# Moving the value product of a row-attention stage next to the scores

## Chip, core and metric

The kernel runs on one NeuronCore of a Trainium2 chip. The metric is the device time of one execution in microseconds; lower is better. TensorE (PE) does the matrix products into PSUM, VectorE (DVE), ScalarE (ACT) and GpSimd (POOL) do elementwise work, and SyncE (SP) issues all DMAs of this kernel.

## The reference, cut to what matters

```python
# first layer: attention along each row of a 64 x 64 image, 8 images, 128 channels
q = jnp.einsum('bchw,oc->bhwo', a, wq) + bq
k = jnp.einsum('bchw,oc->bhwo', a, wk) + bk
v = jnp.einsum('bchw,oc->bhwo', a, wv) + bv
scores = jnp.einsum('bhqc,bhkc->bhqk', q, k) * scale
attn = jax.nn.softmax(scores, axis=-1)
o = jnp.einsum('bhqk,bhkc->bhqc', attn, v)
x1 = a + jnp.transpose(o, (0, 3, 1, 2)) * Wp[0]
# second layer, on x1: a 1x1 projection to 384 channels (qkv), a 5x5 depthwise convolution of it,
# grouped 1x1 products, linear attention with a relu over both, a projection, batch norm, and x1 added
```

All is float32.

## The kernel before

After a short preparation of the weights there are three stages. The first, `phase_a`, does the whole row attention and the first projection of the second layer. The second does the depthwise convolution and the grouped products, the third the linear attention and the output. They run one after the other; each engine's instructions of a stage are written out by hand, and each engine works through its own list in order, held by semaphores.

The first stage walks over 64 steps of 512 pixels (8 image rows), with 128 channels on the partitions. Four steps are a set, which is one turn of the loop; there are 16 sets. The work is a pipeline: the "slot" of step a does the first part of step a, the middle part of step a-1 (called b) and the last part of step a-2 (called c).

Queries and keys are folded into one product, y = (wk^T wq)-weighted x, made in three products of split operands (`x_hi`, `x_lo`: L344 to L346), copied out with a bias by ACT (L445). In a slot PE does in this order: y of step a; the value product of step a (L353), for which x is the stationary operand, 64 pixels at a time, so that the two results of a pair go to partitions 0 to 63 and 64 to 127, that is to two column halves of the array; the transposes of the probabilities of step b (L362), with all 128 columns; the first half of the projections of step c (`project(c, jc, 0)`, L331 to L333), two groups of three products into two PSUM banks; the scores of step a (L375), in the same two column halves as the value product; the output product of step b (L385), in two row halves; the products of keys and values of the second layer (L397); and the second half of the projections (`project(c, jc, 2)`).

DVE does in a slot: the copy of the values out of PSUM (`v_tok`, L520); the copies of the projection with index 1 (`tile_out`, L420, L510, L423); the row maximum (L525) and its subtraction (L529); x1 of step b (L536); the row sum, its reciprocal and the probabilities of step a (L540, L542, L546); and the copies of the projection with index 3. ACT does: the copy of y (L445); the copy of the transposed probabilities (L450); `x_hi` of step a+1 (L435); the copies of the projection with index 0; the exponential (L459); the upper half of x1 (L465); and the copies of the projection with index 2. So the two PSUM banks of the projections (`ps_qkv`) are emptied by ACT (0, 2) and DVE (1, 3), and PE waits for each bank (`even_out`, `odd_out`) before it fills it again. POOL makes the lower halves of x and x1 (L486, L495).

SP stores x1 of step a-2 (L288) and loads x of step a+2 (L106) once x1 of step a-2 is done. In the third slot of a set it also waits until all projections of the set before are copied into `stage`, and stores them, 3 MB in one DMA (L123, called from L295). All of these go through SP's one queue, in order.

Of the kernel before, what the change touches and what calls it, by code (L numbers as in the profile page):

```python
# [34 lines left out]
B, C, H, W = 8, 128, 64, 64  # L35
P = 128
TOK = H * W
ROWS = P // W
# [7 lines left out]
SETS = TILES // SET_TILES  # L46
# [36 lines left out]
def back(it, j, lag, unroll):  # L83

    return it - (lag - j + unroll - 1) // unroll, (j - lag) % unroll


def within(i, n):

    return not isinstance(i, int) or 0 <= i < n  # L90


def past(n, least):

    return not isinstance(n, int) or n >= least
# [136 lines left out]
def phase_a(nc, args, keep, raw_dram, x1_dram):  # L232
    with ExitStack() as ctx:
        def sb(name, shape, dtype=F32):
            return ctx.enter_context(nc.sbuf_tensor(name, shape, dtype))

        def bank(name, shape):
            return ctx.enter_context(nc.psum_tensor(name, shape, F32))

        def sem(name):  # L240
            return ctx.enter_context(nc.semaphore(name))

        x_in, x1 = keep["x_in"], sb("x1", [P, UNROLL, STEP])
# [12 lines left out]
        ps_y, ps_v = bank("ps_y", [P, STEP]), bank("ps_v", [P, STEP_TILES, C])  # L256
# [7 lines left out]
        x_loaded = keep["x_loaded"]  # L264
# [6 lines left out]
        v_mm, v_out = sem("v_mm"), sem("v_out")  # L271
# [4 lines left out]
        qkv_mm, even_out, odd_out = sem("qkv_mm"), sem("even_out"), sem("odd_out")  # L276
# [43 lines left out]
        @block.tensor  # L320
        def _(pe):
            ident = keep["consts"][:, IDENT:IDENT + P]

            def project(c, jc, t):

                for i in range(2):

                    if past(2 * c + t // 2, 1):
                        pe.wait_ge(odd_out if i else even_out, 2 * c + t // 2)
                    at = slice((t + i) * P, (t + i + 1) * P)  # L330
                    pe.matmul(ps_qkv[i][:, 0:QKV], x1_hi[:, jc % 2, at], keep["wqkv_hi"][:], start=True, stop=False)  # L331
                    pe.matmul(ps_qkv[i][:, 0:QKV], x1_hi[:, jc % 2, at], keep["wqkv_lo"][:], start=False, stop=False)
                    pe.matmul(ps_qkv[i][:, 0:QKV], x1_lo[:, jc % 2, at], keep["wqkv_hi"][:], start=False, stop=True).then_inc(qkv_mm, 1)  # L333

            def slot(it, j):
                a = UNROLL * it + j
                (ib, jb), (ic, jc), (ik, jk) = (back(it, j, lag, UNROLL) for lag in (1, 2, 3))
                b, c = a - 1, a - 2
                if within(it, SETS):

                    pe.wait_ge(x_lo_done, a + 1)
                    if past(a, 1):
                        pe.wait_ge(y_out, a)
                    pe.matmul(ps_y[:], keep["wqk_hi"][:], x_hi[:, j % 2, :], start=True, stop=False)  # L344
                    pe.matmul(ps_y[:], keep["wqk_lo"][:], x_hi[:, j % 2, :], start=False, stop=False)
                    pe.matmul(ps_y[:], keep["wqk_hi"][:], x_lo[:, j % 2, :], start=False, stop=True).then_inc(y_mm, 1)  # L346
                    pe.wait_ge(x_loaded[j], 16 * (it + 1))
                    if past(a, 1):
                        pe.wait_ge(v_out, a)

                    for i in range(2 * ROWS):
                        for h in range(2):
                            mm = pe.matmul(ps_v[h * W:(h + 1) * W, i, :], x_in[:, j, (2 * ROWS * h + i) * W:(2 * ROWS * h + i + 1) * W],  # L353
                                           keep["wv_t"][:], start=True, stop=True)
                    mm.then_inc(v_mm, 1)
                if within(ib, SETS):
                    pe.wait_ge(probs_done, b + 1)
                    if past(b, 1):
                        pe.wait_ge(pt_out, b)
                        pe.wait_ge(x1_done, b)  # L360
                    for t in range(2):
                        mm = pe.transpose(ps_pt[:, t, :], probs[:, jb % 2, t].rearrange("p h k -> p (h k)"), ident)  # L362
                    mm.then_inc(pt_mm, 1)
                if within(ic, SETS):
                    pe.wait_ge(x1_lo_done, c + 1)
                    project(c, jc, 0)
                if within(it, SETS):
                    pe.wait_ge(y_out, a + 1)
                    if past(a, 1):
                        pe.wait_ge(probs_done, a)  # L370

                    for t in range(STEP_TILES):
                        for r in range(ROWS):
                            at = t * P + r * W
                            mm = pe.matmul(ps_s[r * W:(r + 1) * W, t, 0:W], y[:, j % 2, at:at + W],  # L375
                                           x_in[:, j, at:at + W], start=True, stop=True)
                    mm.then_inc(s_mm, 1)
                if within(ib, SETS):
                    pe.wait_ge(pt_out, b + 1)
                    pe.wait_ge(v_out, b + 1)  # L380
                    for t in range(2):
                        for r in range(ROWS):
                            for h in range(2):
                                half, at = slice(h * W, (h + 1) * W), t * P + r * W
                                mm = pe.matmul(ps_o[:, h, at:at + W], v_tok[half, jb % 2, ROWS * t + r, :],  # L385
                                               probs_t[half, t, r * W:(r + 1) * W], start=True, stop=True)
                    mm.then_inc(o_mm, 1)
                if within(ik, SETS):

                    pe.wait_ge(even_out, 2 * c)  # L390
                    pe.wait_ge(odd_out, 2 * c)
                    if jk == 0 and past(ik, 1):
                        pe.wait_ge(kv_out, ik)
                    for t in range(STEP_TILES):
                        for g in range(QUADS):
                            rows = slice(g * QUADRANT, (g + 1) * QUADRANT)
                            mm = pe.matmul(ps_kv[rows, 0:KVQ], k1[:, jk % 2, t, rows], v1[:, jk % 2, t, g, :],  # L397
                                           start=jk == 0 and t == 0, stop=jk == UNROLL - 1 and t == STEP_TILES - 1)
                    mm.then_inc(kv_mm, 1)
                if within(ic, SETS):  # L400
                    project(c, jc, 2)

            for j in range(UNROLL):
                slot(0, j)
            with pe.Fori(1, SETS) as it:
                for j in range(UNROLL):
                    slot(it, j)
            for j in range(3):
                slot(SETS, j)

        def tile_out(eng, copy, relu, c, ic, jc, t, done):

            eng.wait_ge(qkv_mm, STEP_TILES * c + t + 1)
            if t < 2 and past(c, 2):
                eng.wait_ge(kv_mm, c - 1)
            if t < 2 and jc == 0 and past(ic, 2):
                eng.wait_ge(raw_stored, 16 * (ic - 1))
            src = ps_qkv[t % 2]
            at = ic % 2 * STAGE
            copy(stage[:, bass.ds(at, STAGE)].rearrange("p (g t d) -> p g t d", g=GROUPS, d=D)[:, :, STEP_TILES * jc + t, :],  # L420
                 src[:, 0:QKV].rearrange("p (g d) -> p g d", d=D))
            relu(k1[:, jc % 2, t, :], src[:, C:2 * C])
            copy(v1[:, jc % 2, t, :, 0:QUADRANT], src[:, 2 * C:3 * C].rearrange("p (g e) -> p g e", e=QUADRANT)).then_inc(done, 1)  # L423
# [84 lines left out]
        def _(dve):  # L508
# [3 lines left out]
            def slot(it, j):  # L512
                a = UNROLL * it + j
                (ib, jb), (ic, jc), (ik, jk) = (back(it, j, lag, UNROLL) for lag in (1, 2, 3))
                b, c = a - 1, a - 2
                if within(it, SETS):
                    dve.wait_ge(v_mm, a + 1)
                    if past(a, 2):
                        dve.wait_ge(o_mm, a - 1)
                    dve.tensor_copy(v_tok[:, j % 2], ps_v[:]).then_inc(v_out, 1)  # L520
                if within(ic, SETS):
                    tile_out(dve, dve.tensor_copy, relu, c, ic, jc, 1, odd_out)
                if within(it, SETS):
                    dve.wait_ge(s_mm, a + 1)
                    dve.tensor_reduce(row_max[:], ps_s[:, :, 0:W], AX.X, ALU.max).then_inc(max_done, 1)  # L525
# [35 lines left out]
            for j in range(UNROLL):  # L561
                slot(0, j)
            with dve.Fori(1, SETS) as it:
                for j in range(UNROLL):
                    slot(it, j)
# [766 lines left out]
```

## Time and profile before

| what | value |
|---|---|
| time, median of 3 runs | 1499.79 us (1498.54 to 1503.43) |
| the profiled execution: its time | 1496.38 us |
| the profiled execution: span of the trace | 1494.5 us |
| granted clock of TensorE, mean over the span | 0.987 |
| PE busy | 1411.2 us, 94% of the span |
| DVE busy | 1234.5 us, 83% |
| ACT busy | 954.4 us, 64% |

The span runs from the first to the last instruction of one profiled execution; the rows further down are from it. Times in rows are microseconds from the start of the span. A matmul's start is recorded, its end is modelled, and consecutive matmuls overlap; so distances are taken from start to start.

### The profile page before, as it was taken

How to read it: one execution, taken by the hardware profiler on the slowest of the kernel's cores; microseconds unless marked ns; L12 is line 12 of the kernel's file. 1: busy time of each engine (PE TensorE's matmuls, PEld its weight loads, DVE VectorE, ACT ScalarE, POOL GpSimd, SP SyncE). 2: the span in 40 equal slices, each digit the busy share in tenths (PEclk: the TensorE clock that was granted, in tenths of full speed). 3: DMA queues.
4: the chain of work that ended last, by engine and by line, in shares of the span. 5: the costliest groups of instructions: out<-in, count | busy, mean ns of one | idle time of the engine just before them, and what ended most of it. 6: DMA issues, size and time to landing. Idle time of an engine off the chain costs nothing. (4 is left out here: it accounts for less than half of the span.)

```text
span 1494.5 us, 39625 instructions
## 1 busy us (share of the span) xinstructions
PE 1411.2 (94%) x13559; PEld 1285.7 (86%) x13559; DVE 1234.5 (83%) x2416; ACT 954.4 (64%) x1671; POOL 487.9 (33%) x375
## 2 busy tenths in 40 slices
PE   5999999999977999999999999999999899999998
PEld 4888888888867999888899988899998799999997
DVE  4777777777768999999999999999997666767665
ACT  3666666666656767766676776666674466666664
POOL 3343334343330111111011111001110477777775
PEclk8999999999998999999999999999999899999999
DMA  5557576676749766677866667786662455555552
GB/s 128 171 180 226 173 226 191 209 210 186 224 147 273 195 165 170 164 187 194 205 163 161 166 166 191 193 204 161 160 163 64 143 165 157 163 156 160 165 156 72
DMA packets 265758, 259.78 MB, mean 174 GB/s; under 512 B 13440, under 2 KB 226688, under 8 KB 259584
## 3 DMA queue, kind: packets, MB, share of 16 engines
q1 hardware_dynamic: 265728, 259.40, 63.3%
q8 instruction: 16, 0.26, 0.1%
q14 instruction: 14, 0.11, 0.0%
HBM read 158.69 MB, written 100.66 MB: 174 GB/s over the span
## 5 line engine op out<-in xcount | busy, mean ns | idle before, releaser
L726 PE MATMUL ps_dw<-raw_hi,hankel_hi 128*128 128x256 f32 x1152 | 347.9, 302 | 23.4 <-DVE raw_lo L891 10.3
L728 PE MATMUL ps_dw<-raw_hi,hankel_lo 128*128 128x256 f32 x1152 | 331.9, 288 | 0.0
L727 PE MATMUL ps_dw<-raw_lo,hankel_hi 128*128 128x256 f32 x1152 | 331.6, 288 | 0.0
L726 PEld LDWEIGHTS ps_dw<-raw_hi,hankel_hi 128*128 128x128 f32 x1152 | 220.5, 191 | 32.9 <-issue 32.9
L891 DVE TENSOR_TENSOR raw_lo<-raw_stage,raw_hi 128x256 fp32r<-128x256 f32 x384 | 234.2, 657 | 11.7 <-ACT raw_hi L829 6.8
L829 ACT CAST raw_hi<-raw_stage 128x512 fp32r<-128x512 f32 x192 | 228.4, 1190 | 9.0 <-DMA raw_stage<-raw_qkv 9.0
L727 PEld LDWEIGHTS ps_dw<-raw_lo,hankel_hi 128*128 128x128 f32 x1152 | 220.6, 192 | 0.0
L728 PEld LDWEIGHTS ps_dw<-raw_hi,hankel_lo 128*128 128x128 f32 x1152 | 220.3, 191 | 0.0
L887 DVE TENSOR_TENSOR hankel_lo<-hankel,hankel_hi 128x768 fp32r<-128x768 f32 x192 | 186.4, 971 | 8.2 <-ACT hankel_hi L824 8.0
L1173 POOL TENSOR_TENSOR att_t_lo<-att_t,att_t_hi 128x1024 fp32r<-128x1024 f32 x64 | 151.3, 2364 | 87.8 <-ACT att_t_hi L1146 87.8
L824 ACT CAST hankel_hi<-hankel 128x768 fp32r<-128x768 f32 x192 | 161.3, 841 | 5.0 <-DVE dw_v L961 4.1
L1141 ACT COPY att_t<-ps_t 128x512 f32<-128x512 f32 x128 | 68.9, 590 | 113.4 <-PE ps_t L1101 113.4
L688 POOL TENSOR_TENSOR hankel<-hankel,consts 128x192 f32<-128x192 f32 x48 | 39.8, 830 | 282.9 <-DMA hankel<-in_taps 276.4
L486 POOL TENSOR_TENSOR x_lo<-x_in,x_hi 128x512 fp32r<-128x512 f32 x64 | 81.6, 1274 | 148.5 <-ACT x_hi L435 148.5
L495 POOL TENSOR_TENSOR x_lo<-x,x_hi 128x512 fp32r<-128x512 f32 x64 | 82.2, 1284 | 118.3 <-ACT x_hi L465 118.3
L420 DVE COPY raw_stage<-ps_qkv 128x384 f32 (+1 forms) x128 | 70.8, 553 | 59.2 <-PE ps_qkv L333 58.8
L1092 PE MATMUL ps_n<-kv_and_ksum,q 128*128 (+1 forms) x512 | 105.8, 289 | 2.0 <-DVE kv_and_ksum L1238 1.0
L1092 PE MATMUL ps_n<-kv_and_ksum,raw_stage 128*128 (+1 forms) x512 | 105.6, 289 | 0.0
L837 ACT CAST dw_t_hi<-ps_tr 128x512 fp32r<-128x512 f32 x64 | 37.4, 584 | 105.7 <-PE ps_tr L745 105.7
L331 PE MATMUL ps_qkv<-wqkv_hi,x_hi 128*128 128x384 f32 x256 | 99.1, 387 | 4.1 <-ACT v L423 2.3
L1216 DVE TENSOR_TENSOR att<-ps_n,den_inv 128x256 f32<-128x256 f32 x256 | 90.8, 418 | 2.9
L1092 PEld LDWEIGHTS ps_n<-kv_and_ksum,q 128*128 128x128 f32 x512 | 84.8, 192 | 9.3 <-issue 2.1
(146 smaller groups left out, 3415.3 us busy)
## 6 DMA issues: line engine op xcount, KB each, us to landing
raw_stage<-raw_qkv SPq DMA_DIRECT2D x48, 1024.0 KB, 8.6
raw_qkv<-raw_stage SPq DMA_DIRECT2D x15, 3072.0 KB, 12.7
hankel<-in_taps SPq DMA_DIRECT2D x96, 292.0 KB, 5.7
hankel<-in_taps SPq DMA_DIRECT2D x96, 290.0 KB, 6.5
x_in<-in_x SPq DMA_DIRECT2D x64, 256.0 KB, 3.6
x_steps<-x SPq DMA_DIRECT2D x64, 256.0 KB, 2.7
q_aggregated<-raw_stage SPq DMA_DIRECT2D x256, 64.0 KB, 2.0
raw_stage<-q_aggregated SPq DMA_DIRECT2D x64, 256.0 KB, 3.3
```

The source lines that it names most:

```text
L331: pe.matmul(ps_qkv[i][:, 0:QKV], x1_hi[:, jc % 2, at], keep["wqkv_hi"][:], start=True, stop=False)
L495: pool.tensor_tensor(x1_lo[:, jb % 2, :], x1[:, jb, :], x1_hi[:, jb % 2, :].bitcast(F32), ALU.subtract).then_inc(x1_lo_done, 1)
L726: pe.matmul(out, hankel_hi[k][:, c, at], raw_hi[k][:, c, :, tiles], start=m == 0, stop=False)
L727: pe.matmul(out, hankel_hi[k][:, c, at], raw_lo[k][:, c, :, tiles], start=False, stop=False)
L728: mm = pe.matmul(out, hankel_lo[k][:, c, at], raw_hi[k][:, c, :, tiles], start=False, stop=m == 2)
L824: act.copy(hankel_hi[k][:], hankel[s][:, 2 * k:2 * k + 2, :]).then_inc(taps_hi_done, 1)
L829: act.copy(raw_hi[k][:, :, :, 1:1 + BATCH_TILES], raw[s][:, :, 2 * k:2 * k + 2].rearrange("p (b t) c -> p c b t", b=B)).then_inc(raw_hi_do ...
L887: dve.tensor_tensor(hankel_lo[k][:], hankel[s][:, 2 * k:2 * k + 2, :], hankel_hi[k][:].bitcast(F32), ALU.subtract).then_inc(taps_lo_done, 1)
L891: sub = dve.tensor_tensor(raw_lo[k][:, c, :, 1:1 + BATCH_TILES], raw[s][:, :, 2 * k + c].rearrange("p (b t) -> p b t", b=B), raw_hi[k][:, ...
L1092: mm = pe.matmul(ps_n[:, t, s * NUM:(s + 1) * NUM], q, nums[:, s, bass.ds(bn_ * NUM, NUM)], start=True, stop=True)
L1173: pool.tensor_tensor(att_lo[:, jt % 2], att_t[:, jt % 2], att_hi[:, jt % 2].bitcast(F32), ALU.subtract).then_inc(att_lo_done, 1)
L1216: dve.tensor_tensor(att[:, jn % 2, t].rearrange("p s (h e) -> p s h e", e=D), src[:, t, :, 0:C].rearrange("p s (h e) -> p s h e", e=D), sp ...
```

## The change

On PE the value product of step a moves from behind y to a place behind the first half of the projections and ahead of the scores of the same step. On DVE its copy moves from ahead of the projection copies with index 1 to a place behind them. What is computed, every tile and every semaphore stay the same.

```diff
                     pe.matmul(ps_y[:], keep["wqk_hi"][:], x_lo[:, j % 2, :], start=False, stop=True).then_inc(y_mm, 1)
-                    pe.wait_ge(x_loaded[j], 16 * (it + 1))
-                    if past(a, 1):
-                        pe.wait_ge(v_out, a)
-
-                    for i in range(2 * ROWS):
-                        for h in range(2):
-                            mm = pe.matmul(ps_v[h * W:(h + 1) * W, i, :], x_in[:, j, (2 * ROWS * h + i) * W:(2 * ROWS * h + i + 1) * W],
-                                           keep["wv_t"][:], start=True, stop=True)
-                    mm.then_inc(v_mm, 1)
                 if within(ib, SETS):
                     pe.wait_ge(probs_done, b + 1)
...
                     project(c, jc, 0)
                 if within(it, SETS):
+                    pe.wait_ge(x_loaded[j], 16 * (it + 1))
+                    if past(a, 1):
+                        pe.wait_ge(v_out, a)
+
+                    for i in range(2 * ROWS):
+                        for h in range(2):
+                            mm = pe.matmul(ps_v[h * W:(h + 1) * W, i, :], x_in[:, j, (2 * ROWS * h + i) * W:(2 * ROWS * h + i + 1) * W],
+                                           keep["wv_t"][:], start=True, stop=True)
+                    mm.then_inc(v_mm, 1)
                     pe.wait_ge(y_out, a + 1)
...
+                if within(ic, SETS):
+                    tile_out(dve, dve.tensor_copy, relu, c, ic, jc, 1, odd_out)
                 if within(it, SETS):
                     dve.wait_ge(v_mm, a + 1)
                     if past(a, 2):
                         dve.wait_ge(o_mm, a - 1)
                     dve.tensor_copy(v_tok[:, j % 2], ps_v[:]).then_inc(v_out, 1)
-                if within(ic, SETS):
-                    tile_out(dve, dve.tensor_copy, relu, c, ic, jc, 1, odd_out)
```

## Rows read from the trace of the kernel before

**Rows 1.** The page, first part: TensorE's busy time, share of the span, instructions.

```profile
PE 1411.2 (94%) x13559; PEld 1285.7 (86%) x13559; DVE 1234.5 (83%) x2416; ACT 954.4 (64%) x1671; POOL 487.9 (33%) x375
```

**Rows 2.** Window's length; busy PE, weight loads, DVE, ACT, POOL; granted clock; DMA share, GB/s.

```profile
200.00:250.00 50.00, 49.76 (x768) 42.04 (x765) 37.70 (x104) 30.68 (x84) 19.45 (x16) 1.00 0.66 199
```

**Rows 3.** Timeline, PE, one slot: start, length, engine, line, names, form, count.

```profile
205.30 0.39 PE L344 MATMUL ps_y<-x_hi,wqk_hi 128*128 128x512 f32 x1
...
205.76 0.40 PE L346 MATMUL ps_y<-x_lo,wqk_hi 128*128 128x512 f32 x1
...
206.09 1.09 PE L353 MATMUL ps_v<-wv_t,x_in 128*64 128x128 f32 x16
...
207.11 0.44 PE L362 MATMUL ps_po<-consts,probs 128*128 128x128 f32 x2
...
207.31 0.42 PE L331 MATMUL ps_qkv<-wqkv_hi,x_hi 128*128 128x384 f32 x1
...
207.91 0.34 PE L331 MATMUL ps_qkv<-wqkv_hi,x_hi 128*128 128x384 f32 x1
...
208.52 0.69 PE L375 MATMUL ps_s<-x_in,y 128*64 128x64 f32 x16
...
209.13 1.11 PE L385 MATMUL ps_po<-probs_t,v_tok 64*128 64x64 f32 x16
...
210.56 0.44 PE L331 MATMUL ps_qkv<-wqkv_hi,x_hi 128*128 128x384 f32 x1
...
211.71 0.39 PE L344 MATMUL ps_y<-x_hi,wqk_hi 128*128 128x512 f32 x1
```

**Rows 4.** Timeline, DVE, the same slot; idle time before it in brackets.

```profile
207.23 0.69 DVE L520 COPY v_tok<-ps_v 128x512 f32<-128x512 f32 x1 [0.53 <-PE ps_v L353]
...
208.73 0.56 DVE L420 COPY raw_stage<-ps_qkv 128x384 f32 x1 [0.81 <-PE ps_qkv L333]
...
209.60 0.41 DVE L525 TENSOR_REDUCE row_max<-ps_s 128x4 f32<-128x256 f32 x1
...
210.45 0.75 DVE L536 SCALAR_TENSOR_TENSOR x<-ps_po,bv_scaled,x_in 128x512 f32<-128x512 f32 x1
...
211.78 0.42 DVE L546 TENSOR_TENSOR probs<-ps_s,row_inv 128x256 f32<-128x256 f32 x1
...
212.12 0.55 DVE L420 COPY raw_stage<-ps_qkv 128x384 f32 x1
...
212.78 0.28 DVE L423 COPY v<-ps_qkv 128x128 f32<-128x128 f32 x1
```

**Rows 5.** Timeline, SyncE's DMA issues; 15 stores of a set, first and last among these.

```profile
57.91 0.41 SPq L123 DMA_DIRECT2D raw_qkv<-raw_stage  x1
...
212.10 0.35 SPq L106 DMA_DIRECT2D x_in<-in_x  x1
213.45 0.39 SPq L123 DMA_DIRECT2D raw_qkv<-raw_stage  x1
217.78 5.15 SPq L288 DMA_DIRECT2D x_steps<-x  x1
223.17 1.03 SPq L106 DMA_DIRECT2D x_in<-in_x  x1
...
239.46 0.39 SPq L123 DMA_DIRECT2D raw_qkv<-raw_stage  x1
...
420.43 0.39 SPq L123 DMA_DIRECT2D raw_qkv<-raw_stage  x1
```

**Rows 6.** Timeline, ACT and PE, the slot with the late load.

```profile
228.76 0.62 ACT L435 CAST x_hi<-x_in 128x512 fp32r<-128x512 f32 x1 [1.52 <-DMA x_in<-in_x]
...
230.14 0.44 PE L331 MATMUL ps_qkv<-wqkv_hi,x_hi 128*128 128x384 f32 x1 [0.24 <-ACT v L423]
```

**Rows 7.** Waits, 60 to 425 us: who, for whom, us, times, longest.

```profile
ACT x_hi L435 <- DMA x_in<-in_x: 19.4, 14, 1.9
...
PE ps_qkv L331 <- ACT v L423: 2.3, 6, 0.6
```

## The prediction

> **What bounds the kernel now.** The page comes first [rows 1]: TensorE (PE) is busy 94% of the span. The change touches the first stage alone, the stretch to about 445 us, so the next view is the windows of that stage [rows 2]: PE busy 49.76 of 50 us at a granted clock of 1.00, VectorE (DVE) 37.70. Read alone, that says PE bounds the stage, and a saved PE gap is saved time. Whether that is so in every slot is the question, and three further views answer it.
>
> The timeline of one slot on PE [rows 3] gives the pieces: y at 205.30, value product 206.09, transposes 207.11, first projections 207.31, scores 208.52, output product 209.13, kv product, second projections 210.56, next y 211.71. A slot is 6.41 to 6.44 us; four slots (a set) are then 25.7 us. The SyncE timeline [rows 5] shows one store of 3 MB per set. The first goes out at 57.91, two in the middle at 213.45 and 239.46, the last of 15 at 420.43; from the first to the last are 14 sets in 362.52 us, so 25.89 us a set, more than the 25.7 of four PE slots. The difference is a wait. Behind the store the next small store occupies the SyncE queue for 5.15 us, where the load just ahead of the big one took 0.35, so the following x load leaves only at 223.17. ScalarE (ACT) gets that x at 228.76, 15.31 us after the store, and has waited 1.52 us for it [rows 6]. ACT then copies the first projection out of its PSUM bank, and PE, whose second projections need that bank, starts them only at 230.14, late by 0.24 us. The table of waits [rows 7] says that ACT waits for x 14 times, once a set, for 19.4 us in all, and that this reaches PE 6 times. So today a loop once per set lies level with PE's own work: store, x load behind it, x_hi on ACT, copy out, second projections, one more whole slot, last copy out, next store. Its length in the set shown is 15.31 + 1.38 (228.76 to 230.14) + 9.32 (230.14 to 239.46) = 26.01 us [rows 5, 6]. PE is full, but a store of 3 MB sets the pace in about half the sets, and PE has only some 0.2 us in hand in the other half. What the change is worth must be read from that loop, not from PE's busy share.
>
> **The change on PE.** The value product, 16 matmul instructions in two column halves, leaves its place between y and the transposes. From the start of y to the first projections are now 2.01 us [rows 3]. The three y products start 0.23 us apart, and transposes to projections takes 0.20. With nothing between, this is 3 x 0.23 + 0.20 = 0.89, so 1.12 us less. This assumes no gap between y and the transposes, both of which use all 128 columns, as none shows between transposes and projections, or between second projections and y. If a gap like the one ahead of the value product stays (206.09 - 205.76 - 0.23 = 0.10), it is 1.02.
>
> In its new place the product comes back ahead of the scores. The gap ahead of it is the one the scores pay today; then come 8 pairs. The row of 16 lasts 1.09 us, one matmul of it 0.28, so pairs follow at (1.09 - 0.28) / 7 = 0.116, a little high because the first pair's start is in it: 0.93 for eight, and I take 0.87, since the scores behind it no longer pay a first-pair start of their own, some 0.05. PE saves 1.12 - 0.87 = 0.25 us a slot, bounds 0.15 (the gap after y stays and 0.93 counts in part) and 0.31 (the transposes' own start vanishes too). Slot: 6.44 to about 6.19. No instruction and no DMA is added or removed; the queues of SyncE, ACT and GpSimd keep their order.
>
> **The change on DVE.** The copy of the value product (0.69 us) moves behind the first projection copy. Today it lies in a place where DVE would wait anyhow, as the idle 0.53 ahead of it and 0.81 behind it show [rows 4]; so there it is free. Now it stands between the projection copy and the row maximum and lengthens the chain from the projections to everything behind them: maximum, subtraction, x1, row sum, probabilities, second copy, store.
>
> Written from T, the start of the first projections [rows 3, 4]: projection copy at T + 1.42 (208.73 - 207.31), done at 2.29; value product at T + 1.20 (where the scores start today), its copy 1.14 later (207.23 - 206.09), so at 2.34, hardly later than DVE is free; row maximum at 3.03; x1 another 0.85 later, 3.88, for which the output product is ready at about 1.20 + 0.93 + 0.62 + 1.11 = 3.86; probabilities 1.33 after x1, 5.21; second copy 5.55, but its projections are ready only at about 2.75 + 1.43 + 0.60 + 0.82 = 5.60, so 5.60; the store 1.33 after that (212.12 to 213.45), 6.93. Today the store follows T by 6.14 (213.45 - 207.31).
>
> **The loop of a set after the change.** From late second projections to the next store: 1.15 to the next y (210.56 to 211.71), 0.89 to T, 6.9 to the store, 8.94 against 9.32 measured. The store, the x load behind it and ACT's 1.38 do not change, as the store still goes out about 1.35 us behind a load and the next load still queues behind it. So a set is shorter by 0.38, with bounds 0.2 (gap after y stays, copy 0.06 late) and 0.55. Against this four PE slots would be 24.8 us, about 0.7 less than the loop of 15.31 + 1.38 + 8.94 = 25.6; so the loop decides in every set, and most of the PE gain turns into a wait of PE for ACT.
>
> **Sum.** Ahead of the first store PE decides in four slots: 4 x 0.25, and the store stands 0.15 nearer to its slot's y: 1.15. Fourteen sets by 0.38: 5.3. Behind the last store no load is late: one slot by 0.25 and the shorter way through the last slot, 0.4: 0.65. Together 7.1 us. The later stages are untouched and start as much earlier. On the profiled execution (span 1494.5, its time 1496.38) this gives 1489.3. That execution is 3.4 under the median of the runs, 1499.79; there it is 1492.7, which is the forecast. The landing of x strays: ACT's wait is 1.4 us in the mean and 1.9 at most [rows 7], and 0.1 us on its mean over 14 sets is 1.4 us of time. With it and the bounds of the loop (0.2 to 0.55), this case reaches from 1488 to 1497.
>
> **Rivals.** *PE bounds the stage after all.* If the x load behind the store gains as much as PE does, or the landing is not tied to the store, each of 63 slots saves 0.25: 15.8 us, 1484. For it speaks a PE that is full in the windows [rows 2]; against it, that sets last longer than four slots [rows 3, 5] and that ACT waits for x in each. I give it 0.08. By the Trainium skill, TensorEngine Tiling (Array Packing), Key Properties, changing the tiling mode drains the engine; two changes of mode fewer a slot would by that rule be this gain in full. The 0.10 us ahead of the value product agrees with the rule; what the loop makes of the gain is a matter of these rows.
>
> *Nothing to be measured.* The loop shortens by 0.2 only, because the transposes keep a gap or find probabilities or x1 late, or x lands 0.2 us later in the mean because the loads come closer together: 14 x 0.2 and 1.8 for the two ends, at most 4 us, 1496 to 1500. The strays of the landing make this likely enough for 0.20.
>
> *DVE becomes the bound, and it is slower.* After the move DVE has no idle place left: 0.87 + 0.69 + 0.85 + 1.33 + 0.34 + 0.94 = 5.02 us of starts in one chain, and 0.82 from the second projection group to its copy (207.91 to 208.73), with some 0.05 for the way back to PE: 5.9 us [rows 3, 4]. That is below 6.19 today, but the probabilities must be done before the transposes, which now come 1.0 us earlier. From 0.55 us more per slot on it decides against the kernel before; at 0.65 more it is 6.55 a slot, 62 x 0.11 = 6.8 us slower, 1506.6. Against it stands the margin; 0.10. The same page of the Trainium skill, PSUM Bottleneck, warns that the copies out of PSUM may become the limit when TensorE gets faster; that would be this case, and DVE's 37.70 of 50 us agrees only that it is near.
>
> **Numbers.** The likeliest, 0.62, gives 1492.7. A measurement of this kernel tells about 0.3%, 4.5 us, from no change. Faster by over 0.3% (below 1495.3): the likeliest and the PE case, 0.70; within it 0.20; slower 0.10. The range leaves out the slower case and the PE case: 1485 to 1499.
>
> **What would show it.** In the profile of the changed kernel: y to first projections 0.9 us; no gap between the value product and the scores; DVE's value copy straight behind the first projection copy, without idle time; ACT's wait for x up from 1.4 to about 3 us a set (x_hi is asked for about a microsecond earlier in its slot, and slots are shorter); PE waiting for ACT ahead of the second projections once a set, some 0.7 us, 14 times; stores about 25.5 us apart. Stores at 24.8 apart would prove the PE case. Slots without a late load over 6.44 would prove the DVE case. A store-to-x_hi time of over 15.5 in the mean would make the forecast too low.

## The result, and the profile after

The changed kernel takes 1520.34 us (1519.37 to 1521.91) against 1499.23 us of the kernel before: a ratio of 1.0139, 95% interval 1.0126 to 1.0152. Some 21 us slower, where 7 us faster had been forecast. The profiled execution has a span of 1520.1 us, 25.6 more than before.

Where the time went can be read from the stores of a set. In SyncE's timeline of the changed kernel the first and the last of the 15 are these:

```profile
59.20 0.40 SPq L123 DMA_DIRECT2D raw_qkv<-raw_stage  x1
...
443.60 0.39 SPq L123 DMA_DIRECT2D raw_qkv<-raw_stage  x1
```

14 sets take 384.40 us, 27.46 each, against 25.89 before [rows 5]: 22 of the 25.6 us lie there, 1.3 ahead of the first store, and the rest behind the last. A slot is now 6.86 us in the mean. The window that answers to [rows 2] shows PE with 3 us less work in the same 50, at the same granted clock of 1.00:

```profile
200.00:250.00 50.00, 46.70 (x724) 40.65 (x723) 36.43 (x100) 29.12 (x80) 17.93 (x14) 1.00 0.62 185
```

PE's timeline of one slot answers to [rows 3]; the brackets name what PE waited for:

```profile
229.28 0.40 PE L344 MATMUL ps_y<-x_hi,wqk_hi 128*128 128x512 f32 x1
...
229.98 0.38 PE L353 MATMUL ps_po<-consts,probs 128*128 128x128 f32 x2
230.76 0.43 PE L331 MATMUL ps_qkv<-wqkv_hi,x_hi 128*128 128x384 f32 x1 [0.40 <-POOL x_lo L495]
...
231.99 1.09 PE L365 MATMUL ps_v<-wv_t,x_in 128*64 128x128 f32 x16
232.91 0.64 PE L375 MATMUL ps_s<-x_in,y 128*64 128x64 f32 x16
233.48 1.11 PE L385 MATMUL ps_po<-probs_t,v_tok 64*128 64x64 f32 x16
...
237.53 0.43 PE L331 MATMUL ps_qkv<-wqkv_hi,x_hi 128*128 128x384 f32 x1 [0.39 <-POOL x_lo L495]
```

The transposes follow y after 0.70 us, with no gap, and the scores follow the value product after 0.92: the two changes of tiling that were to go are gone. But the first projections start 1.48 us after y, not 0.9. They wait for POOL's `x1_lo` (L495), and the table of waits from 60 to 440 us shows this in every slot, while the late x loads, which reached PE 6 times before [rows 7], have left the rows of PE's matmuls:

```profile
PE ps_qkv L331 <- POOL x_lo L495: 26.4, 55, 0.6
...
ACT x_hi L435 <- DMA x_in<-in_x: 20.2, 14, 1.8
```

In each of the 53 slots between 60 and 430 us the first projections start 0.12 to 0.14 us after the end of the lower half.

What makes `x1_lo` late is seen in the timelines of DVE, ACT and POOL in the same slot. DVE's answers to [rows 4]; its idle time is all ahead of the projection copy now, and the value copy follows that copy at once:

```profile
232.21 0.56 DVE L420 COPY raw_stage<-ps_qkv 128x384 f32 x1 [1.57 <-PE ps_qkv L333]
...
233.13 0.69 DVE L522 COPY v_tok<-ps_v 128x512 f32<-128x512 f32 x1
233.74 0.41 DVE L525 TENSOR_REDUCE row_max<-ps_s 128x4 f32<-128x256 f32 x1
...
234.64 0.75 DVE L536 SCALAR_TENSOR_TENSOR x<-ps_po,bv_scaled,x_in 128x512 f32<-128x512 f32 x1
```

ACT makes the upper half of this x1:

```profile
235.42 0.62 ACT L465 CAST x_hi<-x 128x512 fp32r<-128x512 f32 x1 [0.39 <-DVE x L536]
```

and POOL the lower half, idle until then:

```profile
236.12 1.28 POOL L495 TENSOR_TENSOR x_lo<-x,x_hi 128x512 fp32r<-128x512 f32 x1 [3.11 <-ACT x_hi L465]
```

From start to start: first projections 230.76, their copy 1.45 later, value copy 0.92, row maximum 0.61, x1 0.90, upper half of x1 0.78, lower half 0.70, and 1.41 later the first projections of the next slot. That is 6.77 us and it closes on itself: each first projection depends, through DVE, ACT and POOL, on the one before. The same loop in the kernel before runs through [rows 3, 4] and two kinds of row that the prediction didn't look at, ACT's

```profile
211.24 0.62 ACT L465 CAST x_hi<-x 128x512 fp32r<-128x512 f32 x1 [0.34 <-DVE x L536]
```

and POOL's, from the timeline of the kernel before:

```profile
211.94 1.28 POOL L495 TENSOR_TENSOR x_lo<-x,x_hi 128x512 fp32r<-128x512 f32 x1 [2.11 <-ACT x_hi L465]
```

1.42 + 0.87 + 0.85 (projections, copy, maximum, x1 at 210.45), 0.79, 0.70, and 1.41 as above: 6.04 us, in a slot of 6.44. It had 0.4 us in hand: there the lower half ends 0.52 us ahead of the next first projections (the median of 56 slots), where 0.13 is enough in the changed kernel. The change put 0.61 us of value copy into it; the other 0.12 up to 6.77 are small differences in the same distances.

### The profile page after: what moved, and what is told of

Its sections match the earlier page's. It is cut to its first block and busy times, and to the rows that moved or that the text cites. A ratio compares the mean times of both kernels' runs of the same rounds, so it can differ in the third digit from the quotient of the medians.

```text
span 1520.1 us, 39625 instructions
## 1 busy us (share of the span) xinstructions
PE 1410.2 (93%) x13559; PEld 1296.2 (85%) x13559; DVE 1236.1 (81%) x2416; ACT 952.5 (63%) x1671; POOL 484.7 (32%) x375
## 5 line engine op out<-in xcount | busy, mean ns | idle before, releaser
L495 POOL TENSOR_TENSOR x_lo<-x,x_hi 128x512 fp32r<-128x512 f32 x64 | 82.0, 1282 | 189.1 <-ACT x_hi L465 189.1
L459 ACT ACTIVATE ps_s<-shifted 128x256 f32<-128x256 f32 x64 | 24.8, 388 | 116.0 <-DVE shifted L529 116.0
```

Of the source, the lines that this page charges most:

```text
L495: pool.tensor_tensor(x1_lo[:, jb % 2, :], x1[:, jb, :], x1_hi[:, jb % 2, :].bitcast(F32), ALU.subtract).then_inc(x1_lo_done, 1)
```

## The experiments

Theory L says that this loop sets the slot. Theory D puts the cause on DVE's chain alone, theory S on the loads behind the store. All edits are in the first stage. Each ratio is to runs of the kernel before made alongside, whose medians were 1496.5 to 1499.4 us.

**The lower half of x1 in two pieces** (POOL; each half of the projections waits for its own).

```diff
-pool.tensor_tensor(x1_lo[:, jb % 2, :], x1[:, jb, :], x1_hi[:, jb % 2, :].bitcast(F32), ALU.subtract).then_inc(x1_lo_done, 1)
+for half in range(2):
+    at = slice(half * STEP // 2, (half + 1) * STEP // 2)
+    pool.tensor_tensor(x1_lo[:, jb % 2, at], x1[:, jb, at], x1_hi[:, jb % 2, at].bitcast(F32), ALU.subtract).then_inc(x1_lo_done, 1)
...
-pe.wait_ge(x1_lo_done, c + 1)         # ahead of project(c, jc, 0)
+pe.wait_ge(x1_lo_done, 2 * c + 1)     # ahead of project(c, jc, 0); 2 * c + 2 ahead of project(c, jc, 2)
```

> The changed kernel, but GpSimd makes the lower half of x1 in two pieces of 256 columns, and each half of the projections waits for its own piece only. Theory L (the new place of the first projections closes a loop over x1, its upper half on ACT, its lower half on GpSimd, and the next first projections, 6.8 us a slot, of which GpSimd's operation is 1.28): about 0.62 us a slot come off, 6.2 us a slot, 1490 to 1498 us. Theory D (the value copy in DVE's chain alone makes the slot long, GpSimd's being last is its consequence): no shorter than the chain of DVE, 1515 to 1521. Theory S (late x loads behind the store): 1520.

Measured: 1493.34 us, ratio to before 0.9965 (0.995 to 0.9979). Nothing in DVE's or PE's order differs from the changed kernel; 27 us came back from 0.6 us of POOL per slot. Theories D and S, which both said 1515 or more, fall. (Only the last of the three products of a group reads the lower half, L333; a wait placed there was not run.) Its waits from 60 to 420 us:

```profile
ACT x_hi L436 <- DMA x_in<-in_x: 35.2, 14, 3.1
...
PE ps_qkv L331 <- ACT v L424: 10.3, 14, 1.3
```

Its first and its last store in SyncE's timeline:

```profile
56.38 0.85 SPq L123 DMA_DIRECT2D raw_qkv<-raw_stage  x1
...
417.17 0.39 SPq L123 DMA_DIRECT2D raw_qkv<-raw_stage  x1
```

The loop over the store that the prediction described shows here: PE waits for ACT once a set, 14 times, 0.74 us each (0.7 was foretold), and ACT for x 2.5 us a set (about 3). But a set takes 25.77 us, where about 25.5 was foretold.

**The value copy behind x1**: with its waits, out of DVE's chain up to x1, and ahead of the row sum.

```diff
-dve.tensor_copy(v_tok[:, j % 2], ps_v[:]).then_inc(v_out, 1)
 dve.tensor_reduce(row_max[:], ps_s[:, :, 0:W], AX.X, ALU.max).then_inc(max_done, 1)
...
                                              op0=ALU.add, op1=ALU.add).then_inc(x1_done, 1)
+dve.tensor_copy(v_tok[:, j % 2], ps_v[:]).then_inc(v_out, 1)
```

> The changed kernel, but DVE's value copy stands behind x1 and no longer ahead of the row maximum. Theory L: x1 is held by the output product as well, which now follows the value product on PE and is ready no earlier than about 1.2 us after its start, so the loop keeps its 6.8 us: 1515 to 1525. Theory D: 0.6 us a slot come off, 1485 to 1497.

Measured: 1521.6 us, 1.0146 (1.0129 to 1.0163). With 0.6 us out of DVE's chain up to x1 nothing is gained. In its table of waits x1 now stands for the output product in each of 53 slots:

```profile
DVE x L531 <- PE ps_po L385: 12.8, 53, 0.3
```

The value product, ahead of the output product on PE, holds x1 as late as the value copy did: 3.91 us behind the first projections, 3.90 in the changed kernel (medians). The copy has not left DVE's list, though. It now stands ahead of the probabilities, and PE waits for these, ahead of the transposes, in 39 of the 53 slots. Whether they hold the slot instead is seen in the rows of POOL and PE:

```profile
201.48 1.29 POOL L495 TENSOR_TENSOR x_lo<-x,x_hi 128x512 fp32r<-128x512 f32 x1 [3.15 <-ACT x_hi L465]
...
202.40 0.44 PE L353 MATMUL ps_po<-consts,probs 128*128 128x128 f32 x2
202.90 0.44 PE L331 MATMUL ps_qkv<-wqkv_hi,x_hi 128*128 128x384 f32 x1
```

They do not: the projections stand 0.50 us behind the transposes, where 0.20 would do [rows 3], and 0.13 behind the end of the lower half; in all 53 slots that last distance is 0.12 to 0.14. The change lengthened the loop on two ways at once, and undoing this one alone is worth nothing.

**The DVE part alone**, PE's order as before.

```diff
+tile_out(dve, dve.tensor_copy, relu, c, ic, jc, 1, odd_out)
 dve.tensor_copy(v_tok[:, j % 2], ps_v[:]).then_inc(v_out, 1)
-tile_out(dve, dve.tensor_copy, relu, c, ic, jc, 1, odd_out)
```

> The kernel before, with the change on DVE alone: PE's order is the old one, the value copy stands behind the first projection copy. Theory L: the copy lengthens the same loop, now 1.42 + 0.87 + 0.66 + 0.85 + 0.78 + 0.70 + 1.41 = 6.69 us against 6.44 of PE: slower, 1508 to 1517. A rival, that PE's order alone is the cause: 1497 to 1502.

Measured: 1509.32 us, 1.0068 (1.0051 to 1.0084). The first and the last store in its SyncE timeline:

```profile
57.88 0.41 SPq L123 DMA_DIRECT2D raw_qkv<-raw_stage  x1
...
431.24 0.39 SPq L123 DMA_DIRECT2D raw_qkv<-raw_stage  x1
```

26.67 us a set is 6.67 a slot; the expected loop was 6.69. Nothing of PE's order is different here. Its table of waits does not name POOL for PE, but the rows of a slot show the lower half as the last to arrive, 0.13 us ahead of the projections, which stand 0.35 behind the transposes:

```profile
203.40 1.28 POOL L495 TENSOR_TENSOR x_lo<-x,x_hi 128x512 fp32r<-128x512 f32 x1 [2.91 <-ACT x_hi L465]
...
204.46 0.44 PE L362 MATMUL ps_po<-consts,probs 128*128 128x128 f32 x2
204.81 0.44 PE L331 MATMUL ps_qkv<-wqkv_hi,x_hi 128*128 128x384 f32 x1
```

That distance is 0.12 to 0.14 in 51 of the 55 slots between 60 and 430 us, so the loop alone does it. It also shows that the DVE part by itself costs about half of the 21 us.

**The PE part alone**, DVE's order as before.

```diff
+dve.tensor_copy(v_tok[:, j % 2], ps_v[:]).then_inc(v_out, 1)
 tile_out(dve, dve.tensor_copy, relu, c, ic, jc, 1, odd_out)
-dve.tensor_copy(v_tok[:, j % 2], ps_v[:]).then_inc(v_out, 1)
```

> The change on PE alone: the value product stands next to the scores, DVE copies the values ahead of the first projection copy, as before. Theory L: DVE now waits for the value product before it copies the projection, so x1 comes about 0.9 us later in the loop, 7.6 us a slot, 1555 to 1580 us. A rival, that the output product holds x1 and DVE's order plays no part: 1518 to 1523.

Measured: 1563.62 us, 1.0439 (1.0422 to 1.0457), as expected. In its table of waits DVE stands for the value product in each slot, with the projection copy behind it:

```profile
DVE v_tok L520 <- PE ps_v L365: 126.7, 48, 2.8
...
PE ps_qkv L331 <- POOL x_lo L495: 28.4, 48, 0.6
```

**The halving in the old order.** The two edits of the first experiment, made to the kernel before.

> The kernel before, with GpSimd's lower half of x1 in two pieces and each half of the projections waiting for its own. Theory L: in the old order the whole lower half is ready about 0.47 us before the first projections start, so the halving buys nothing: 1496 to 1502. A rival, that halving helps by itself in any order, 6 us or more (as from 1499 to 1493): below 1494.

Measured: 1496.72 us, 0.9998 (0.9988 to 1.0007). The halving is no gain of its own; it pays only where the loop binds.

**The lower half of x1 made twice in the old order.** It measures what the loop had in hand before.

```diff
+pool.tensor_tensor(x1_lo[:, jb % 2, :], x1[:, jb, :], x1_hi[:, jb % 2, :].bitcast(F32), ALU.subtract).then_inc(lo_first, 1)
+pool.wait_ge(lo_first, a)
 pool.tensor_tensor(x1_lo[:, jb % 2, :], x1[:, jb, :], x1_hi[:, jb % 2, :].bitcast(F32), ALU.subtract).then_inc(x1_lo_done, 1)
```

> The kernel before, with GpSimd making the lower half of x1 twice, the second on top of the first; PE's and DVE's order are the old ones. It measures how much the loop over x1 has in hand in the old order. Theory L: the lower half is ready 0.47 us before the first projections start, a way of 0.14 us to PE included 0.33, so of the added 1.28 us some 0.95 come through, 7.4 us a slot: 62 x 0.95 = 59 us, 1545 to 1560. A rival, that GpSimd's work is hidden in the old order (33% busy) and waits of PE on it come from the new order alone: 1495 to 1502.

Measured: 1559.45 us, 1.0421 (1.0402 to 1.044). PE's and POOL's rows in its timeline:

```profile
202.89 0.43 PE L331 MATMUL ps_qkv<-wqkv_hi,x_hi 128*128 128x384 f32 x1 [0.82 <-POOL x_lo L497]
...
207.53 1.29 POOL L495 TENSOR_TENSOR x_lo<-x,x_hi 128x512 fp32r<-128x512 f32 x1 [3.18 <-ACT x_hi L465]
208.90 1.26 POOL L497 TENSOR_TENSOR x_lo<-x,x_hi 128x512 fp32r<-128x512 f32 x1
...
210.30 0.43 PE L331 MATMUL ps_qkv<-wqkv_hi,x_hi 128*128 128x384 f32 x1 [0.74 <-POOL x_lo L497]
```

A slot is 7.41 us (202.89 to 210.30). The second operation starts 1.37 us after the first; 6.04 + 1.37 = 7.41. The loop read from the rows of before is thus measured, and so are the 0.4 us that it had in hand in an order in which POOL was busy a third of the time.

**The value product behind the output product**, the value copy behind x1; nothing halved.

```diff
-mm = pe.matmul(ps_v[h * W:(h + 1) * W, i, :], x_in[:, j, ...], keep["wv_t"][:], start=True, stop=True)
-mm.then_inc(v_mm, 1)
 pe.wait_ge(y_out, a + 1)
...
 mm.then_inc(o_mm, 1)
+mm = pe.matmul(ps_v[h * W:(h + 1) * W, i, :], x_in[:, j, ...], keep["wv_t"][:], start=True, stop=True)
+mm.then_inc(v_mm, 1)
```

> The changed kernel with the value product moved on, behind the output product, and DVE's value copy behind x1; nothing is halved. Theory L: the value product no longer stands ahead of the output product that x1 needs, so the loop is 1.42 + 0.87 + 0.45 + 0.45 + 0.78 + 0.70 + 1.41 = 6.1 us, below PE's own 6.3; sets near 25.5: 1488 to 1497 us. With vtok_late (1521.6), which differs in PE's order alone, it tells whether the place ahead of the output product is the second half of the cause. A rival, that the early first projections always wait for GpSimd: above 1510.

Measured: 1494.61 us, 0.9988 (0.9978 to 0.9997). Against the kernel with the late value copy (1.0146) PE's order alone is different, the value copy still stands ahead of the probabilities, and all of the loss is gone: the place ahead of the output product was the second half of the cause.

**The store on another queue, in the old order.** SyncE no longer issues it; ACT does, behind `x_hi`.

```diff
-store_raw(sp, keep, raw_dram, it - 1, 0, GROUPS, raw_stored)      # SyncE, third slot of a set
+store_raw(act, keep, raw_dram, it - 1, 0, GROUPS, raw_stored)     # ACT, the same slot, with the same waits
```

> The kernel before, with the 3 MB store issued from ACT's DMA queue. By the loop over the store of the prediction, a set falls from 25.89 us to PE's four slots, 25.75: 1.5 to 3 us less, 1496 to 1498. If PE alone bounds the kernel before: no change, 1499. What halves_actq (1485.94) lies below this kernel is then what the new place of the value product is worth with neither of the two loops in its way: 63 slots by 0.13 to 0.25 us are 8 to 16 us.

Measured: 1493.59 us, 0.998 (0.9971 to 0.999). Its stores, the first two and the last, on ACT's timeline:

```profile
58.55 0.44 ACTq L123 DMA_DIRECT2D raw_qkv<-raw_stage  x1
84.29 0.40 ACTq L123 DMA_DIRECT2D raw_qkv<-raw_stage  x1
...
418.55 0.41 ACTq L123 DMA_DIRECT2D raw_qkv<-raw_stage  x1
```

14 sets in 360.00 us, 25.71 each, PE's four slots. The loop over the store was real in the kernel before, and small: 2 to 3 us.

**Both loops eased, in the new order**: the halved lower half, and the store on ACT's queue.

> As lo_halves, and the 3 MB store of a set is issued from ACT's DMA queue instead of SyncE's, so that x loads no longer queue behind it. Theory L with the loop over the store that the prediction described: stores in lo_halves stand about 25.5 us apart, here four slots of 6.2 us, 24.9: 6 to 9 us below lo_halves, 1483 to 1490. If that loop over the store doesn't hold the slots: the same as lo_halves within 3 us.

Measured: 1485.94 us, 0.9914 (0.9898 to 0.9931), the fastest of all and 7.4 us below the halving alone. Its first and last store, now on ACT's timeline:

```profile
56.02 0.44 ACTq L123 DMA_DIRECT2D raw_qkv<-raw_stage  x1
...
409.37 0.41 ACTq L123 DMA_DIRECT2D raw_qkv<-raw_stage  x1
```

One slot on POOL, on ACT and on PE's weight loads (PEld), which show the wait here:

```profile
206.13 1.43 POOL L502 TENSOR_TENSOR x_lo<-x,x_hi 128x256 fp32r<-128x256 f32 x2 [2.90 <-ACT x_hi L470]
...
206.50 0.27 ACT L422 COPY v<-ps_qkv 128x128 f32<-128x128 f32 x1
...
206.92 0.19 PEld L329 LDWEIGHTS ps_qkv<-wqkv_hi,x_hi 128*128 128x128 f32 x1 [0.20 <-POOL x_lo L502]
```

353.35 us for 14 sets, 25.24 each, 6.31 a slot: 0.12 below the old order with the store moved: 0.9914 against 0.998, 0.7% or some 10 us. The halving, which these two kernels differ in as well, gave nothing in the old order. But the loop over x1 is only shorter here, not open. In each of 58 slots the projections start 0.79 to 0.80 us after POOL begins the lower half, and 0.15 to 0.17 after ACT's last copy out of their bank, which stands behind the upper half of the same x1. So 0.12 us is what the new place gives while this loop still sets the slot; what it gives with the loop quite out of the way no run shows.

The Trainium skill, DMA: Bandwidth & Descriptors, Queues, rings and completion order, says that each DMA engine takes turns between the queue rows that it has work for. That agrees with these two kernels: ACT waits for no x load any more, where [rows 7] had 14 waits.

**The upper half in two pieces as well**, on top of this.

```diff
-act.copy(x1_hi[:, jb % 2, :], x1[:, jb, :]).then_inc(x1_hi_done, 1)
+for half in range(2):
+    at = slice(half * STEP // 2, (half + 1) * STEP // 2)
+    act.copy(x1_hi[:, jb % 2, at], x1[:, jb, at]).then_inc(x1_hi_done, 1)
```

> As halves_actq (1485.94), and ACT's upper half of x1 is made in two pieces as well, so that GpSimd starts after the first. Theory L: halves_actq has slots of 6.31 us, of which PE's own work is 6.25 (starts added up) and the rest a wait for the first piece of the lower half; the first upper piece is ready 0.25 us sooner, the wait goes: 62 x 0.06 = 4 us, 1480 to 1484. If halves_actq is already held by PE's work alone: 1485 to 1487; if ACT's extra instruction (some 0.1 us) is on the loop: 1488 and more.

Measured: 1487.91 us, 0.9937 (0.992 to 0.9954): no gain. By its stores a set takes 25.38 us, against 25.24: rather a loss, though the intervals of the two ratios overlap. A slot of its timeline shows what comes last:

```profile
207.13 0.71 ACT L472 CAST x_hi<-x 128x256 fp32r<-128x256 f32 x2 [0.56 <-DVE x L545]
...
207.61 1.43 POOL L504 TENSOR_TENSOR x_lo<-x,x_hi 128x256 fp32r<-128x256 f32 x2 [2.70 <-ACT x_hi L472]
...
208.29 0.27 ACT L422 COPY v<-ps_qkv 128x128 f32<-128x128 f32 x1
...
208.70 0.41 PE L329 MATMUL ps_qkv<-wqkv_hi,x_hi 128*128 128x384 f32 x1
```

Two pieces take ACT 0.71 us, not 0.62. ACT's last copy out of the projection bank, which stands behind them, ends at 208.56, and PE starts 0.14 later, the way it also takes from POOL. The first lower piece was ready well before. ACT's copy had become the last to arrive, 0.14 to 0.15 ahead of the projections in all 58 slots; that the 0.09 is all of the loss was not separated out.

## Why the prediction was wrong, point by point

- **The step that failed** is the one on PE: "With nothing between, this is 3 x 0.23 + 0.20 = 0.89." It took the first projections to be free to start when PE reaches them. They wait for POOL's lower half of x1, which no row of the prediction shows; measured are 1.48 us, with a wait on POOL 55 times, and slots of 6.86 us in place of 6.19. The same omission stands in "the queues of SyncE, ACT and GpSimd keep their order", which costs them at nothing because their lists stay as they are.
- **The chain on DVE** was sized nearly right. x1 was put at T + 3.88 and stands at 3.88 (230.76 to 234.64). The output product was put level with it, and the kernel with the late value copy shows that it is. What was not asked is who waits for x1: ACT and POOL, and through them the next T. Followed on with the distances of the kernel before (0.79 and 0.70, and the 1.28 that the lower half takes), the lower half ends at T + 6.65, later than a slot of 6.19 or of 6.44: that there would be a loss was to be had from before the change.
- **The rival on DVE** had the sign and the wrong loop: through the probabilities and the projection banks, 5.9 us, with margin. The loop that decided was a branch that leaves DVE at x1. It was given 0.10. What was to prove it, slots over 6.44 us without a late load, did show (6.77 to 6.95), but it could not tell that loop from this one.
- **PE's gain** of 0.25 us a slot has not been seen in full: with both loops eased a slot is 6.31, against 6.43 in the old order. These 0.12 lie below the lower bound of 0.15, but the loop over x1 still holds that slot, so how far 0.25 was too high stays open.
- **The loop over the store** was right as a mechanism, as the kernels with the store on ACT's queue show; in the changed kernel it plays no part, since slots of 6.86 us leave it time. Its gain was over-counted even so: 0.38 was taken off the 26.01 us of the one set shown, while the mean is 25.89 [rows 5], from which the loop of 25.63 leaves 0.26. Measured with the halved lower half are 25.77, so 0.12 a set and not 0.38. That this kernel's 1493.34 us lie next to the forecast of 1492.7 is in part luck. (Four PE slots of 24.8 are 0.8 below that loop, not 0.7, which changes nothing.)
- The slots of the changed kernel alternate between about 6.77 and 6.95 us within a set. The longer ones have x1 held up to 0.18 us by the output product; the remainder was not followed up.

## What to carry to other kernels

In a software pipeline a move is judged by the loops that it lies on: take each chain from an instruction round to the same instruction in the next turn, over every engine, add up start to start, and compare the sum with the period. A loop with 0.4 us in hand in 6.44 shows no wait of TensorE and still forbids adding 0.6. Where two changes lengthen a loop on separate ways, undoing one of them can show nothing, because the other still holds it.

## What the runs showed that was not expected

An engine busy for a third of the span held the slot: 1.28 us of GpSimd's work, made twice, cost 62 us. Splitting it cost little: two operations of 256 columns take 1.43 us together, one of 512 takes 1.28. The same split on ACT, 0.71 for 0.62, gave no time back. And with the product moved next to the one that uses the same column halves, the scores start 0.92 us after it where the transposes, with all columns, started 1.02 after it [rows 3]. The Trainium skill, TensorEngine Tiling (Array Packing), Key Properties, has it that a change of the tiling mode drains the engine; the 0.10 us agrees, and the time of the whole kernel shows how little that says of a kernel's time.
